# Reordering a two-layer kernel: split fp32r convolution, Toeplitz products before the experts, expert results scattered to token order

### What is the reference?

```python
x = L0_attn_x                                   # (32, 256, 128), fp32
xn = _layernorm(x)
x = x + lightning_attn(xn)  + gelu_ffn(xn)      # layer 0, binarised FFN weights
xn = _layernorm(x)                              # "x2" in the kernel
# layer 1, token mixer (S4D)
xz = einsum('bld,ed->bel', xn, W_in); xc, z = split(xz, 2)       # 256 channels each
xc = silu(causal_conv4(xc, conv_w) + conv_b)
y  = causal_long_conv(xc, k) + xc * D                            # k from 8 poles a channel
attn = einsum('bhl,dh->bld', y * silu(z), W_out)
# layer 1, mixture of experts: 8 experts, 2 a token, inner width 448
h = rms_weight * xn * rsqrt(mean(xn**2) + 1e-6)
top_w, top_i = top_k(softmax(h @ gate_w.T), 2);  top_w /= sum(top_w)
moe = sum over the 2 choices of top_w * ((silu(h @ w1.T) * (h @ w3.T)) @ w2.T)
out = x + attn + (xn + moe)
```

### Which lines change?

The block order becomes: layer 0; routing, convolution and Toeplitz products; experts; gates, output and sum. The convolution's operands are split into a high and a low fp32r part (layer 0 stores both) and multiplied in three passes. The normalised rows stay in SBUF, each with four more words that hold the number of the row in token order; GpSimd scatters them from there, first all first choices, then all second choices. The long-convolution kernels are computed by VectorE. Each expert tile reads its rows' numbers, and GpSimd scatters its result to them, so that the last block reads shares with plain DMAs. The residual rows go to DRAM and come back in the last block. The gate product of layer 0 stands in the next pass of the pipeline, and ScalarE, not VectorE, scales the rows.

```diff
@@ layer0_block, TensorE, pass b
+                if old:
+                    pe.wait_ge(backl_ready, b - 1)
+                    for c in range(TPS):
+                        last = t.matmul(m0[:, c * E:(c + 1) * E], x2T[par][:, c * P:(c + 1) * P], gate[:], start=True, stop=True)
+                    last.then_inc(lg_done, 1)
...
-                if prev:
-                    pe.wait_ge(x2T_ready, b)
-                    for c in range(TPS):
-                        last = t.matmul(m0[:, c * E:(c + 1) * E], x2T[nb][:, c * P:(c + 1) * P], gate[:], start=True, stop=True)
-                    last.then_inc(lg_done, 1)
@@ layer0_block, ScalarE
-                    a.activation(x2T[nb][:], m0[:], ACT.Copy).then_inc(x2T_ready, 1)
+                    a.activation(x2T[nb][:], m0[:, 0:S], ACT.Copy).then_inc(x2T_ready, 1)
+                    a.activation(backh[nb][:], m0[:, S:2 * S], ACT.Copy).then_inc(backh_ready, 1)
+                    act.wait_ge(r_ready, b)
+                    for c in range(TPS):
+                        last = a.activation(hrows[:, bass.ds(2 * b - 2 + c, 1), 0:D].rearrange("p a d -> p (a d)"), xn2[:, c, :], ACT.Copy,
+                                            scale=rstd[:, 2, c:c + 1])
+                    last.then_inc(hh_ready, 1)
@@ route_and_convolve_block, GpSimd
+            def scatter(k, t):
+                n = k * TILES + t
+                sent = row_sent[n % FLIGHT]
+                reach(pool, sent, 16 * (n // FLIGHT))
+                g.indirect_dma_start(d["slot_in"], bass.IndirectOffsetOnAxis(ap=slot[:, k, t:t + 1], axis=0),
+                                     hrows[:, t, :], None).then_inc(sent, 16)
@@ route_and_convolve_block, TensorE
-                        t.matmul(bank_x[par][:, q], xp[par][:, o:o + P], wtap[:, k, :], start=(k == 0), stop=False)
-                    last = t.matmul(bank_x[par][:, q], ones[0:1, :], cb[:], start=False, stop=True)
+                        high, low = xph[par][:, o:o + P], xpl[par][:, o:o + P]
+                        t.matmul(out, high, wtaph[:, k, :], start=(k == 0), stop=False)
+                        t.matmul(out, high, wtapl[:, k, :], start=False, stop=False)
+                        t.matmul(out, low, wtaph[:, k, :], start=False, stop=False)
+                    last = t.matmul(out, onesr[:], biasr[:], start=False, stop=True)
...
+            def products(g, par):
+                pe.wait_ge(xg_ready, g + 1)
+                pe.wait_ge(t_loaded[par], 8 * (g - par) + 16)
+                reach(pe, y_ready, g - 1)
...
+            pairwise(pe, GROUPS, products)
@@ route_and_convolve_block, the DMA queue (RING = 2)
+            sp.wait_ge(s_kout, 32)
+            sp.wait_ge(s_free, 1)
+            sp.wait_ge(x_done, B)
+
+            def toeplitz(g, turn):
+                reach(sp, y_done, g - RING + 1)
+                rows = bass.AP(d["kpad"].tensor, g * (GB * (P + S)) + 1, [[1, P], [P + S, GB], [1, S]])
+                sp.dma_start(tt[turn], rows).then_inc(t_loaded[turn], 16)
+
+            in_turns(sp, GROUPS, RING, toeplitz)
@@ experts_block, the DMA queue
-                if second:
-                    par = ph % 2
-                    sp.wait_ge(o_ready, m - 1)
-                    sp.dma_start(slots_out[bass.ds(m - 2, 1)].rearrange("a p d -> p (a d)"), orow[par][:]).then_inc(stored[par], 16)
@@ experts_block, VectorE, pass m (RING = 4)
                 if ahead:
+                    ring = (ph + 1) % RING
+                    dve.wait_ge(row_loaded[ring], 4 * (m + 1 - ring) + 16)
+                    reach(dve, stored[ring], 4 * (m + 1 - ring))
+                    v.tensor_tensor(home[ring][:], hrow[ring][:, D:D + 1], number_of[:, bass.ds(m + 1, 1)], ALU.max).then_inc(home_ready, 1)
                     dve.wait_ge(high_ready, m + 2)
                     reach(dve, ag_done, m)
                     v.tensor_tensor(hTl[1 - par][:], bank_h[:, 0:P], hTh[1 - par][:].bitcast(F32), ALU.subtract).then_inc(hT_ready, 1)
@@
                 if second:
                     dve.wait_ge(o_done, m - 1)
-                    reach(dve, stored[par], 8 * (m - 2 - par))
-                    v.tensor_copy(orow[par][:], bank_o[par][:, 0:P]).then_inc(o_ready, 1)
+                    ring = (ph - 2) % RING
+                    reach(dve, stored[ring], 4 * (m - 2 - ring))
+                    v.tensor_copy(orow[ring][:], bank_o[par][:, 0:P]).then_inc(o_ready, 1)
@@ experts_block, GpSimd
+            def scatter(m, ring):
+                wait_apart(pool, (s_in, 32), (home_ready, m + 1), (o_ready, m + 1))
+                g.indirect_dma_start(d["shares"], bass.IndirectOffsetOnAxis(ap=home[ring][:, 0:1], axis=0),
+                                     orow[ring][:], None).then_inc(stored[ring], 16)
+
+            def body(m, ph, ahead, first, turn, second):
+                if second:
+                    scatter(m - 2, (ph - 2) % RING)
@@ mix_and_combine_block, the DMA queue
+            def expert_shares(q, turn):
+                reach(sp, added1, 2 * TPS * (q - RING + 1))
+                for k in range(2):
+                    sp.dma_start(got[turn][:, k], shares[bass.ds(q, 1), :, k].rearrange("a p t d -> p (a t) d")).then_inc(got_loaded[turn], 16)
@@ mix_and_combine_block, GpSimd
-            def gather(t, par):
-                reach(pool, added1, t - RING + 1)
-                g.tensor_copy(idx[par][:].unsqueeze(2), slot[:, :, bass.ds(t, 1)]).then_inc(idx_ready, 1)
-                wait_apart(pool, (s_ready, 1), (idx_ready, t + 1))
-                for k in range(2):
-                    g.indirect_dma_start(got[par][:, k, :], None, d["slot_out"],
-                                         bass.IndirectOffsetOnAxis(ap=idx[par][:, k:k + 1], axis=0)).then_inc(gathered[par], 16)
```

More of the change, by code:

```diff
@@ L41 @@
 SCW = S + P
+ROW = D + 4
 KT = NKV // 2
@@ L282, in layer0_block @@
         xnTh, xnTl = ([sb(f"xnT_{n}{i}", [P, S], F32R) for i in range(2)] for n in ("high", "low"))
-        x2T = [sb(f"x2T{i}", [P, 2 * S]) for i in range(2)]
-        hh = [sb(f"h_rows{i}", [P, TPS, D]) for i in range(2)]
+        x2T = [sb(f"x2T{i}", [P, S]) for i in range(2)]
+        backh, backl = ([sb(f"x2T_back_{n}{i}", [P, S], F32R) for i in range(2)] for n in ("high", "low"))
+        hrows = w["h_rows"]
         raw = [sb(f"head_rows{i}", [P, 2, S]) for i in range(2)]
@@ L316, in layer0_block @@
         ss_ready, ve3, r_ready, hh_ready = sem("ss_ready"), sem("ve3"), sem("r_ready"), sem("hh_ready")
-        x2T_stored, hh_stored = ([sem(f"{n}_stored{i}") for i in range(2)] for n in ("x2T", "hh"))
+        backh_ready, backl_ready, s_rows = sem("x2T_back_high_ready"), sem("x2T_back_low_ready"), sem("s_row_numbers")
+        x2T_stored = [sem(f"x2T_stored{i}") for i in range(2)]
+        x1_stored = sem("x1_stored")
         block = ctx.enter_context(nc.Block())
@@ L381, in _ @@
             sp.wait_ge(s_zeroed, 16 * (B + 1))
-            for stored in x2T_stored + hh_stored:
-                sp.wait_ge(stored, 16 * (B // 2))
+            for stored in x2T_stored:
+                sp.wait_ge(stored, 48 * (B // 2))
+            sp.wait_ge(x1_stored, 16 * B)
         @block.gpsimd
@@ L702, in body @@
                     mask(b, 0)
+                if old:
+                    dve.wait_ge(r_ready, b - 1)
+                    dve.wait_ge(lg_done, b - 1)
+                    for c in range(TPS):
+                        last = v.tensor_scalar(logits[:, bass.ds(2 * b - 4 + c, 1), :].rearrange("p a e -> p (a e)"),
+                                               m0[:, c * E:(c + 1) * E], rstd[:, 2, c:c + 1], None, ALU.mult)
+                    last.then_inc(lg_ready, 1)
+                if cur:
                     join(q_item(b, 1), slot_of(par, 2), qs[1], landed(b, par, 2))
@@ L733, in body @@
                 if prev:
[L734 to L743, removed]
+                    dve.wait_ge(backh_ready, b)
+                    reach(dve, x2T_stored[nb], 24 * (b - 1 - nb))
+                    v.tensor_tensor(backl[nb][:], m0[:, S:2 * S], backh[nb][:].bitcast(F32), ALU.subtract).then_inc(backl_ready, 1)
             iterations(dve, body)
-SCRATCH = {"slot_in": (SLOTS, D), "slot_out": (SLOTS, D), "kpad": (CH, P + S),
-           "x2T": (B, P, 2 * S), "h_rows": (B, S, D)}
+SCRATCH = {"slot_in": (SLOTS, ROW), "shares": (SLOTS + 2 * B * S, D), "kpad": (CH, P + S),
+           "x2T": (B, P, S), "x2T_high": (B, P, S), "x2T_low": (B, P, S), "x1": (B, S, D)}
 def in_turns(eng, count, ring, body):
@@ L778, in route_and_convolve_block @@
         logits, slot, weight, tile_expert = w["logits"], w["slot"], w["weight"], w["tile_expert"]
-        xs, w13h, w13l = w["xs"], w["w13h"], w["w13l"]
+        xs, w13h, w13l, hrows = w["xs"], w["w13h"], w["w13l"], w["h_rows"]
+        TB = TPS * B
         full = [P, TILES, E]
         earlier, ones = sb("earlier_sb", [P, P]), sb("ones_sb", [P, P])
+        onesr = sb("ones_rounded", [2, P], F32R)
         eid, tid = sb("expert_minus", [P, E]), sb("tile_ids", [1, SLOT_TILES])
```

(207 more changed lines are left out.)

292 lines of the change are left out of this document (106 added, 186 removed).

### What did one profiled run look like?

The page is one execution under the profiler, slowest core; times in us unless marked ns, Lnnn a source line. Parts: engine busy times, 40 slices in busy tenths (PEclk is TensorE's granted clock), DMA queues, the critical chain, the costliest instruction groups (busy, mean ns, idle before and its releaser), DMA issues. The chain is left out here.

```text
span 1746.5 us, 39958 instructions
## 1 busy us (share of the span) xinstructions
PE 1559.0 (89%) x12260; PEld 1282.6 (73%) x12261; DVE 973.7 (56%) x1986; ACT 631.4 (36%) x1349; POOL 554.8 (32%) x914
## 2 busy tenths in 40 slices
PE   1899999999999999999856888699999999898866
PEld 1688888888888888888734566499999999554446
DVE  4687788788778878877566000133333333233364
ACT  1344344344434434443310111244444444222283
POOL 0022232223222222322207776685000000266625
PEclk9999999999999999999968999799999999899999
DMA  7232232323223222322262232111111111599704
GB/s 224 54 85 70 80 84 66 81 78 84 69 78 84 68 80 79 83 69 80 58 187 71 92 93 87 46 52 53 46 47 47 47 47 46 165 325 310 231 23 126
DMA packets 185429, 165.71 MB, mean 95 GB/s; under 512 B 25442, under 2 KB 155876, under 8 KB 185156
## 3 DMA queue, kind: packets, MB, share of 16 engines
q1 hardware_dynamic: 174868, 142.60, 28.6%
q0 software_dynamic: 8320, 17.19, 3.2%
q10 hardware_dynamic: 2208, 5.51, 1.0%
HBM read 79.87 MB, written 43.38 MB: 71 GB/s over the span
## 5 line engine op out<-in xcount | busy, mean ns | idle before, releaser
L1154 DVE TENSOR_TENSOR slot_rowsT_low<-bank_rowsT,slot_rowsT_high 128x128 fp32r<-128x128 f32 x136 | 39.6, 291 | 398.0 <-ACT slot_rowsT_high L1137 398.0
L680 DVE TENSOR_TENSOR probs<-bank_s,decay 128x768 f32<-128x768 f32 x256 | 233.3, 952 | 26.3 <-PE bank_s L458 25.7
L458 PE MATMUL bank_s<-q_roped,k_roped 64*128 64x256 f32 (+1 forms) x2048 | 204.8, 340 | 6.3 <-DVE q_roped L694 4.1
L470 PE MATMUL bank_av<-probs,v_rows 128*64 128x256 f32 (+1 forms) x2048 | 195.9, 334 | 0.0
L458 PEld LDWEIGHTS bank_s<-q_roped,k_roped 64*128 64x128 f32 x2048 | 168.9, 189 | 34.8 <-issue 10.3
L866 PE MATMUL bank_x<-wtap,x2T_back 128*128 128x256 f32 x512 | 136.8, 413 | 51.7 <-DMA x2T_back<-scratch_x2T 35.8
L581 ACT ACTIVATE attn_outT<-bank_av 128x512 f32<-128x512 f32 x128 | 76.7, 599 | 286.0 <-PE bank_av L470 286.0
L470 PEld LDWEIGHTS bank_av<-probs,v_rows 128*64 128x64 f32 x2048 | 127.4, 137 | 52.9 <-issue 1.0
L866 PEld LDWEIGHTS bank_x<-wtap,x2T_back 128*128 128x128 f32 x512 | 97.7, 201 | 87.6 <-issue 44.3
L395 POOL TENSOR_SCALAR ln_var_eps<-ln_mean_var 128x2 f32<-128x2 f32 x64 | 14.5, 227 | 454.1 <-issue 255.1
L1133 ACT ACTIVATE silu_a<-bank_a 128x448 f32<-128x448 f32 x136 | 74.0, 544 | 221.1 <-PE bank_g L1098 221.1
(11 more groups left out here) (251 smaller groups left out, 3193.9 us busy)
## 6 DMA issues: line engine op xcount, KB each, us to landing
head_turned<-head_rows SPq DMA_DIRECT2D x640, 64.0 KB, 2.0
toeplitz<-scratch_kpad SPq DMA_DIRECT2D x32, 1024.0 KB, 7.4
slot_rows<-scratch_slot_in SPq DMA_DIRECT2D x136, 64.0 KB, 1.8
scratch_slot_out<-slot_result SPq DMA_DIRECT2D x136, 64.0 KB, 1.6
scratch_x2T<-x2T SPq DMA_DIRECT2D x32, 256.0 KB, 2.1
scratch_slot_in<-zero_rows SPq DMA_DIRECT2D x32, 256.0 KB, 2.3
x<-in_x SPq DMA_DIRECT2D x8, 512.0 KB, 7.3
scratch_h_rows<-h_rows SPq DMA_DIRECT2D x32, 128.0 KB, 1.9
```

Source lines behind the costliest of these rows:

```text
L458: last = t.matmul(bank_s[j][:, h, c * S:c * S + S - c * P], kf[par][r, u // 2, c * P:(c + 1) * P], qs[u][r, j, c * P:S], start=True, stop= ...
L470: last = t.matmul(bank_av[h * HD:(h + 1) * HD, j * S + c * P:(j + 1) * S], vb[:, c, g * HD:(g + 1) * HD], pp[u % 2][:, j, h, c * S:c * S + ...
L680: v.tensor_tensor(pp[u % 2][:, j], bank_s[j][:, :, 0:SCW], decay[:, 2 * u + j], ALU.mult).then_inc(mask_ready, 1)
```

### How long did it take before?

| what | value |
|---|---|
| profiled execution, its own time | 1748.28 us |
| its span | 1746.5 us, mean granted TensorE clock 0.971 |
| TensorE (PE) busy | 1559.0 us, 89% |
| VectorE (DVE) / ScalarE (ACT) / GpSimd (POOL) busy | 973.7 / 631.4 / 554.8 us |
| convolution, one fp32 matmul record, 128x256 (two records a product) | x512, mean 413 ns |
| layer 0, one fp32r matmul record, 128x256 (L437, queries) | x256, mean 284 ns |
| indirect scatters into slot order, L844 | x128, mean 988 ns on GpSimd |
| indirect gathers, L1296 | x128, mean 974 ns on GpSimd |
| Toeplitz loads | x32, 1024 KB each, 7.4 us to landing |

### What did the forecast say?

The prediction took the experts to decide, with VectorE waiting each pass for a whole scatter. From 1745 us, minus 78, 105 and 8, plus 146 and 222, it summed to 1922 and predicted 1920 us, range 1850 to 2010.

### Faster or slower?

Change in run time: +12.0%.

The changed kernel takes 1954.56 us (median of 4, 1952.15 to 1957.72), the kernel before 1744.18 us: the ratio is 1.1203, 95% interval 1.1178 to 1.1227.

A forecast was written before the change was run, and what follows sets the result against it.

The forecast's parts named there:

- the experts decide: Experts: every pass holds one whole scatter despite four buffers; about 4.5 us a pass, 612 us instead of 389, 222 us more.
- the scatter with its ways: Experts' pass: 0.96 us on GpSimd, 0.3 to 0.8 us ahead, 1.45 us after its end; about 3 us.
- VectorE's own work: Experts' pass: 1.06 us a tile, plus some 0.45 us for the new operation and handovers.
- The convolution with the Toeplitz products: Middle stages: convolution at 3.2 us a batch, 78 us less; Toeplitz products alone at 4.5 us a group, 146 us more.
- The last block: Last stage: plain loads of 16 MB, some 65 us in place of 165 for gathers, less waiting in outputs; 105 us less.
- the first layer: Layer 0: loses a TensorE wait for the gate product, an estimated 8 us less.
- the sum of 1922 us: Whole kernel: 1745 - 78 - 105 - 8 + 146 + 222 = 1922 us.
- the other terms: Convolution, last stage, first layer and Toeplitz terms without the experts' wait: 1700 us if the scatter's completion is hidden.

### Why was the prediction right, and which term was not?

The main cause of the 210 us is a wait with no slack in the experts' pipeline. In pass m VectorE writes the destination numbers ("home") of tile m+1 into a ring of four, and so first waits until the scatter of tile m-3 is stored. But VectorE releases that scatter with its last operation of pass m-1. Every pass therefore holds one complete scatter: 1.19 us of VectorE, 0.79 us until GpSimd starts, 0.96 us of GpSimd, 1.46 us until the completion is seen, together 4.40 us where TensorE needs 2.7 to 2.8. The experts went from 381.5 to 600.3 us. With the home written two passes later and every other operation as it was, they took 382.7 us and the kernel 1740.16 us: 214 us of the change's time hang on the place of this one small operation.

- That the experts decide, and why, was right. The prediction read it from the order of VectorE's operations, and sized it from a scatter's rows in another stage: 4.5 us a pass, 222 us in all. Measured were 4.40 us between two homes and 218.8 us in all. The parts were a little off and made up for each other: the scatter with its ways took 3.21 us where about 3 had been forecast, VectorE's own work 1.19 us where 1.5 had been.
- That the scatter itself would be the cost is ruled out twice. With the home later, all 136 scatters ran and GpSimd was busy for 14 of 40 us. With a plain store in place of the scatter and the wait kept, a pass still took 3.15 us. How long the result takes to DRAM only sets what the wait costs: a pass takes 4.45 us with the scatter, 3.15 with the plain store, and 2.83 with the scatter and the home two passes later.
- The convolution with the Toeplitz products was forecast at 68 us more (78 saved, 146 added), and took 64.1 more, but by errors that offset each other. From its first matmul to its last the convolution took 128.2 us (910.7 to 1038.9) in place of 216.5 (886.9 to 1103.4): 88 us saved, though a batch takes 4.0 us and not the estimated 3.2. The forecast had taken 5.7 us a batch for the old kernel, a steady window's pace; over the whole stretch it was 6.8, with 39.3 us in which TensorE waited, mostly for loads, where the changed kernel waits 1.0 us. At the 0.12 us at which the products of a half batch follow each other, a batch of 26 would take 3.1 us; but around each of its two bias products three steps take 0.74 us (992.37 to 993.11). The Toeplitz products run at 4.74 us a group (32 from 1046.5 to 1198.2 us) instead of the forecast 4.5, with waits for loads of 63.2 us in sum and a granted clock of 0.74 to 0.87 (means of windows that hold both levels, 1.2 and 2.4 GHz).
- The last block was forecast 105 us shorter with plain loads in place of gathers, and was 100.2 shorter. From the experts' last tile to where the chain of work leaves the gathers it had taken 168 us; from the same start to the last gate product it now took 74 (forecast 165 and 65). Which of two causes did it is not shown: the gathers are gone, and so are the Toeplitz products and their 32 MB of loads from the same stretch, where the DMA engines were busy all the time (share 1.01 from 1520 to 1600 us).
- The step that failed is the first layer. The prediction said that moving the gate product removes a TensorE wait and gains 8 us. The stretch up to the convolution became 23.8 us longer, and this 32 us miss is nearly all that lies between the sum of 1922 us and the measured 1954.56. The visible wait for ScalarE, 0.3 us a batch, was a layer over a longer one: TensorE had to wait for VectorE's next query there anyway. From the last scores of one batch to the first of the next the trace shows 6.11 us before (451.07 to 457.18) and 6.11 us after (457.31 to 463.42), with and without the product between them; after, 1.03 us of it is a wait for that query. Before, the product stood in that hole; in its new place, behind the next scores, it costs its full 0.5 us a batch. Leaving it out saved 16.7 us of the changed kernel's layer 0 (816.1 to 799.4 us), and 1.2 us of the old one's (799.6 to 798.4).
- The other 7 us of the first stretch were not tested. The trace has them between the last copy of attention outputs and the first convolution matmul, 33.8 us where there were 24.7 (1.8 us were gained ahead of the first copy): TensorE's wait just before that matmul grew from 12.3 to 20.1 us. The profile names a load of the convolution's input as what ended it, and VectorE's preparation of the split taps and bias (904.2 to 909.8 us) ends 0.9 us ahead of the matmul; which of the two sets the 7.8 us stays open.
- So with the experts' wait gone the kernel still took 1740.16 us, and not the 1700 us that the other terms gave: 31 of these 40 us lie ahead of the first convolution matmul, which in that run came 22.6 us later than in the kernel before and not 8 us earlier.

On the DMA's share, the Trainium skill, in "DMA: Bandwidth & Descriptors", section "Anatomy of one DMA — SWDGE (gpsimd) path", says that most of a DMA's roughly 2 us of fixed time is the confirmation that its last byte has landed, and that the semaphore moves only then. This case's trace agrees in the size of the whole, 2.2 us (median) from a scatter's issue to its landing; 1.46 us of the loop lie behind the scatter's end on GpSimd, and no run shows how much of that is the confirmation. The plain store, which the sync queue and not GpSimd issues, took 1.90 us from the copy's end to the waiting operation.

### What carries over to other kernels?

For each wait on a ring buffer, count the slack in passes from the operation that releases the old use to the wait for it, in the order of the engine's own program: the number of buffers alone says nothing when an early stage of the pipeline writes into a ring that a late stage frees. Move the write close to its use first; more buffers were not tried here. And before a piece of work is moved off a wait, ask what the engine would wait for next in that place: work that fills a hole is free there, and can cost its full time in a place where the engine does not wait.

### What did the runs show of the hardware?

In the experts of the changed kernel TensorE worked for 2.9 us and then waited 1.5 us, pass after pass, and kept a granted clock of 1.00, the upper level of 2.4 GHz (busy for 27 of 40 us, 1740 to 1780 us). In the Toeplitz products it was busy for 25.5 of 40 us (1140 to 1180 us), with waits of 2.5 to 4.2 us for loads between stretches of 2 to 6 us, and had 0.87, a mean of the two levels 1.2 and 2.4 GHz. So nearly equal busy shares came with different clocks. Neither the length of the waits nor that of the stretches was varied alone.
